# Scores of an attention block in pairs of float16 products, keys prepared one tile ahead, and a packed bias product in the feed-forward block

### What is the reference?

```python
kv_c = kv @ W_kvc
q_c = q @ W_dq
q_nope = (q_c @ W_uq); q_rope = rope(q_c @ W_qr)
k_nope = (kv_c @ W_uk); v = (kv_c @ W_uv); k_rope = rope(kv_c @ W_kr)
scores = (q_nope . k_nope + q_rope . k_rope) * scale
good = (k_ids <= seg) & (k_ids >= seg - 8)
attn = softmax(where(good, scores, -1e30))
x = x + (attn @ v) @ W_o

def bit_linear(x, w, b):          # rounded rows of x, ternary w
    gamma_x = clip(max(abs(x), axis=-1), 1e-5)
    x_dq = clip(round(x * 127 / gamma_x), -128, 127) * gamma_x / 127
    gamma_w = clip(mean(abs(w)), 1e-5)
    w_dq = clip(round(w / gamma_w), -1, 1) * gamma_w
    return x_dq @ w_dq.T + b
x = x + bit_linear(silu(bit_linear(n(x), gate)) * bit_linear(n(x), val), out)
```

### What was edited?

Each float32 query and key of the scores becomes an upper float16 part and a lower one scaled by 4096 (`LOW`). A head's two float32 products of 96 columns become three float16 products of 96 columns, and for each two heads three of 192 columns. The parts of the keys are made in a staging area during unit 2 of the tile before, and copied over in unit 3. The rotary halves lie so that the rotation takes two operations on 64 partitions instead of four on 32, and PE projects the rotary queries ahead of the latent ones. In the feed-forward block the four bias products of two chunks stand together, ahead of the weights, each on 32 rows of its own; chunks go in pairs, the hidden layer is transposed in two parts of eight instead of four of four, and the norm is taken two tiles ahead. The norm, the rounding and the first gate and value products of feed-forward tile 0 move into the last attention tile.

```diff
                 def scores(i, u):
...
-                        nc.tensor.matmul(o, ql[g % 2][:, hh, :], kwin[:, :], start=False, stop=False)
-                        mm = nc.tensor.matmul(o, qrt[g % 2][:, hh // 2, :], krz[:, hh % 2, :], start=False, stop=(j == HU - 1))
...
+                        for q, k in ((0, 0), (0, 1), (1, 2)):
+                            nc.tensor.matmul(o, q16[g % 2][:, q, hh, :], kk[:, k, :], start=False, stop=False)
+                        if j % 2:
+                            for q, k in ((0, 0), (0, 1), (1, 2)):
+                                mm = nc.tensor.matmul(bk[:, (j - 1) * KW:(j + 1) * KW], qr16[g % 2][:, q, hh // 2, :],
+                                                      kr3[:, k, :, :], start=False, stop=(j == HU - 1 and q == 1))
...
                 def ql_out(i, g):
...
+                    nc.scalar.activation(q16[g % 2][:, 0, :, :], latent, ACT.Identity, scale=qsc).then_inc(S["lat_hi"], 1)
+
+                def rope_high(i, g):
...
+                    act.wait_ge(S["rope_sum"], G + 1)
+                    wait(act, S["sc_done"], G - 1)
+                    nc.scalar.activation(qr16[g % 2][:, 0, :, :], tA[:, :, :], ACT.Identity, scale=1.0 / LOW).then_inc(S["rope_hi"], 1)
...
-                        p_high(U, u % 2)
                         if u == 0:
                             keys_out(i)
                         if not (first and u == 0):
                             ol_high(U - 1, (u - 1) % 2)
+                        p_high(U, u % 2)
...
+                def latent_low(i, g):
+
+                    G = i * NG + g
+                    dve.wait_ge(S["lat_hi"], G + 1)
+                    nc.vector.scalar_tensor_tensor(out=q16[g % 2][:, 1, :, :], in0=q16[g % 2][:, 0, :, :], scalar=lsc,
+                                                   in1=ps_qa[:, :].rearrange("p (h n) -> p h n", h=GH),
+                                                   op0=ALU.mult, op1=ALU.subtract).then_inc(S["ql_ready"], 1)
+
+                def rope_low(i, g):
+
+                    G = i * NG + g
+                    dve.wait_ge(S["rope_hi"], G + 1)
+                    nc.vector.scalar_tensor_tensor(out=qr16[g % 2][:, 1, :, :], in0=qr16[g % 2][:, 0, :, :], scalar=LOW, in1=tA[:, :, :],
+                                                   op0=ALU.mult, op1=ALU.subtract).then_inc(S["qr_ready"], 1)
...
-                    for q in range(4):
-                        here, there = slice(32 * q, 32 * q + 32), slice(32 * (q ^ 1), 32 * (q ^ 1) + 32)
+                    for here, there in ((slice(0, 64), slice(64, P)), (slice(64, P), slice(0, 64))):
...
-                        p_low(U, u % 2)
...
+                        if W == 1 and g < NG - 1:
+                            latent_low(i, g + 1)
+                            rope_low(i, g + 1)
+                        elif W == 1 and not last:
+                            latent_low(i + 1, 0)
+                            rope_low(i + 1, 0)
                         if not (first and u == 0):
                             latent_out(U - 1, (u - 1) % 2)
-                        if u == 0:
+                        p_low(U, u % 2)
...
+                        if u == 2 and W == 1 and not last:
+                            stage_keys(i + 1)
...
-            def gate_val(t, c):
-                C = t * FC + c
-                if c == 0:
+            def gate_val(t, pair):
+
+                C = t * FC + 2 * pair
+                if pair == 0:
                     pe.wait_ge(S["xqT_ready"], t + 1)
...
-                    nc.tensor.matmul(ps[c % 2][:, :], sxT, brow[:, n, c * 512:(c + 1) * 512],
-                                     start=False, stop=True).then_inc(S[done], 1)
...
+                wait(pe, S["s_ready"], C)
+                wait(pe, S["h_ready"], C)
+                for g in range(4):
+                    rows = slice(32 * g, 32 * g + 32)
+                    nc.tensor.matmul((ps_g, ps_v)[g % 2][g // 2][:, :], sxT[rows, :], brow[rows, pair, :], start=True, stop=False)
+                for half in range(2):
+                    c = 2 * pair + half
+                    for ps, w, done in ((ps_g, tern_g, "gate_ps"), (ps_v, tern_v, "val_ps")):
+                        for k in range(KD):
+                            mm = nc.tensor.matmul(ps[half][:, :], xqT[:, k, :], w[:, k, c * 512:(c + 1) * 512],
+                                                  start=False, stop=(k == KD - 1))
+                        mm.then_inc(S[done], 1)
...
                 U = T * NU
+                out_proj(U - 2, T - 1, NU - 2)
+                pe.wait_ge(scores_read, U)
+                pe.wait_ge(S["tern_done"], NM * WCH)
+                pe.wait_ge(S["brow_ld"], 16 * 24)
+                gate_val(0, 0)
                 turn_probs(U - 1)
                 pe.wait_ge(S["kv_ready"], T)
                 mix(U - 1, T - 1)
...
+                out_proj(U - 1, T - 1, NU - 1, ended=S["op_last"])
```

More of the change, by code:

```diff
@@ L41 @@
 NARROW = 96
+LOW = 4096.0
 NEG = -1e30
@@ L219, in key_windows @@
             return KB, KW, kwin, krz, kvwin, ol
+        halves = win[:, 0:2 * LK].bitcast(F16)
+        keys, staged = halves[:, 0:9 * NARROW], halves[:, 9 * NARROW:18 * NARROW]
+        kk, st_kk = (k[:, 0:3 * NARROW].rearrange("p (s k) -> p s k", s=3) for k in (keys, staged))
+        kr3, st_kr = (k[:, 3 * NARROW:].rearrange("p (s n k) -> p s n k", s=3, n=2) for k in (keys, staged))
+        factors = sb("factors", [P, 16])
+        um, iu, w1, w2, qsc, lsc, nkn, sexp, nsexp, i34, u1i, nk12 = (factors[:, n:n + 1] for n in range(12))
+        rk, rk4 = factors[:, 12:14], factors[:, 14:16]
         mask4 = sb("mask", [P, LK], BF16)
@@ L309, in _ @@
             pieces(0)
+            sp.wait_ge(S["brow_zero"], 1)
+            sp.wait_ge(S["bias_step"], 8)
+            for r, part in enumerate((0, 1, 2, 0, 1, 0)):
+                for g in range(4):
+                    half = slice(64 * (g // 2), 64 * (g // 2) + 64)
+                    sp.dma_start(brow[32 * g + r:32 * g + r + 1, :, :], bsplit[half, part, g % 2, :]).then_inc(S["brow_ld"], 16)
             with sp.Fori(WCH + 1, T - 1) as i:
@@ L441, in project @@
                     pe.wait_ge(S["qc_ready"], i + 1)
+                    wait(pe, S["rope_ab"], G)
+                    for j in range(GH // 2):
+                        c = g * GH // 2 + j
+                        o = ps_qb[:, j * P:(j + 1) * P]
+                        for w, q in ((0, 0), (0, 1), (1, 0)):
+                            nc.tensor.matmul(o, qr1[:, w, c, :], qcs[:, 0, q, :], start=(w + q == 0), stop=False)
+                        nc.tensor.matmul(o, qr2h[:, c, :], qcs[:, 1, 1, :], start=False, stop=False)
+                        mm = nc.tensor.matmul(o, qr2l[:, c % 4, :], qcs[:, 1 + c // 4, 0, :], start=False, stop=True)
+                    mm.then_inc(S["qr_done"], 1)
                     wait(pe, S["ql_ready"], G)
@@ L524, in tile @@
                                 latent_q(i + 1)
+                            if g == 2 and last:
+                                pe.wait_ge(S["kv_ready"], T)
+                                turn_xq(0)
                         if not (first and u == 0):
@@ L581, in turn_h @@
[L581 to L587, removed]
+                nc.tensor.transpose(ps_xt[:, 256:320].bitcast(BF16), sxs[:, :, :].rearrange("p g n -> p (g n)"),
+                                    identb[:, :]).then_inc(S["xt2"], 1)
@@ L588, in turn_h, with down @@
+            def turn_h(t, par):
+                for b in range(2):
+                    pe.wait_ge(S["hq_ready"], 2 * t + 1 + b)
+                    wait(pe, S["hqT_ready"], 2 * t - 1 + b)
+                    for k in range(8):
+                        mm = nc.tensor.transpose(ps_tr[b][:, :].bitcast(F16)[:, k * P:(k + 1) * P],
+                                                 h_low[par][:, (8 * b + k) * P:(8 * b + k + 1) * P], identh[:, :])
                     mm.then_inc(S["tr_done"], 1)
-            def down(t, pieces):
+            def down(t):
@@ L599, in ffn @@
             def ffn(t, par, first=False, last=False):
-                gate_val(t, 0)
+                if not first:
+                    gate_val(t, 0)
+                    turn_h(t - 1, 1 - par)
                 gate_val(t, 1)
[L602 to L609, removed]
@@ L612, in ffn @@
                 if not first:
-                    down(t - 1, range(FK // 2, FK))
+                    down(t - 1)
             pe.wait_ge(S["flag_ready"], 1)
             spread = pe.value_load(flag_i[0:1, 0:1], min_val=0, max_val=4 * T)
-            with pe.If(spread < 1):
+            with pe.If(spread > 0):
+                phase1(WMAX)
+            with pe.Else():
                 phase1(1)
[L619 to L623, removed]
+            pe.wait_ge(S["out_added"], T)
             ffn(0, 0, first=True)
@@ L651, in q_out, with square @@
                 nc.scalar.activation(csT[:, :, :], ps_prep[:, 2 * P:4 * P].rearrange("p (k n) -> p k n", k=2),
```

(144 more changed lines are left out.)

295 lines of the change are left out of this document (162 added, 133 removed).

### What does the profiler show before the change?

How to read it: one execution, slowest core, us unless ns; L and a number is a source line. 1 busy time by engine, 2 the same in 40 slices (tenths; PEclk the granted TensorE clock), 3 DMA queues, 4 the chain that set the end, 5 groups by cost and what they waited for, 6 DMA issues and landing times.

```text
span 864.6 us, 18377 instructions
## 1 busy us (share of the span) xinstructions
PE 801.6 (93%) x6273; PEld 535.7 (62%) x6298; DVE 569.6 (66%) x1508; ACT 531.4 (61%) x1239; POOL 205.8 (24%) x314
## 2 busy tenths in 40 slices
PE   4877699999999999899999999999869999999995
PEld 2444587787787787687787787787424454454542
DVE  6767656656656756566666666666546888878872
ACT  1567467667667667386686686686526556465562
POOL 2070213213213213123123123122201222222221
PEclk9968999999999999899999999999989999999999
DMA  9962020110220210111201101201000000000000
GB/s 338 374 187 87 7 75 12 74 73 8 78 73 7 78 73 7 72 30 57 73 27 58 73 24 61 73 27 54 16 3 13 13 24 24 12 24 12 24 25 25
DMA packets 21649, 51.74 MB, mean 60 GB/s; under 512 B 3952, under 2 KB 7152, under 8 KB 21488
## 3 DMA queue, kind: packets, MB, share of 16 engines
q1 hardware_dynamic: 18288, 40.84, 13.1%
q0 software_dynamic: 3328, 10.49, 3.8%
HBM read 47.08 MB, written 4.19 MB: 59 GB/s over the span
## 4 chain that ended last, share of the span: by engine, by line
PE 76%; DVE 10%; issue 4%; ACT 3%; POOL 3%; SPq 2%; DMA 1%; DVEq 0%; POOLq 0%; ACTq 0%
PE bank L506 15%; PE bank L575 12%; PE bank L595 6%; PE bank L477 6%; PE bank L476 6%; PE bank L447 5%; PE bank L495 4%; DVE tB L1240 3%; PE bank L578 3%; PE bank L484 3%; PE bank L456 2%; PE bank L382 2%; PE bank L471 2%; PE bank L586 2%; PE bank L421 2%
## 5 line engine op out<-in xcount | busy, mean ns | idle before, releaser
L506 PE MATMUL bank<-vo,win 128*128 128x512 f16 x768 | 177.3, 380 | 0.0
L958 POOL TENSOR_TENSOR qrt<-tA,tB 128x256 f32<-128x256 f32 x64 | 46.2, 722 | 413.3 <-DVE tB L1240 413.3
L575 PE MATMUL bank<-tern,stage 128*128 128x512 bf16 x489 | 130.2, 385 | 7.1 <-issue 5.2
L506 PEld LDWEIGHTS bank<-vo,win 128*128 128x128 f16 x768 | 75.1, 98 | 91.8 <-issue 1.8
L1259 DVE TENSOR_TENSOR psplit<-pr_all,psplit 128x384 f16<-128x384 f32 x64 | 35.7, 558 | 128.9 <-ACT psplit L755 128.9
L1240 DVE TENSOR_TENSOR tB<-bank,csT 32x256 f32<-32x256 f32 x256 | 107.6, 420 | 3.5
L477 PE MATMUL bank<-win,qrt 128*128 128x96 f32 x512 | 100.6, 279 | 0.0
L476 PE MATMUL bank<-win,ql 128*128 128x96 f32 x512 | 98.5, 275 | 0.0
L743 ACT COPY pt_sb<-bank 96x1024 f16<-96x1024 f16 x64 | 64.4, 1006 | 53.6 <-PE bank L484 53.6
L755 ACT CAST psplit<-pr_all 128x384 f16<-128x384 f32 x64 | 32.6, 509 | 95.2 <-POOL pr_all L976 95.2
L575 PEld LDWEIGHTS bank<-tern,stage 128*128 128x128 bf16 x512 | 49.3, 99 | 61.1 <-issue 8.9
(11 more groups left out here) (214 smaller groups left out, 1650.4 us busy)
## 6 DMA issues: line engine op xcount, KB each, us to landing
stage<-in_gate SPq DMA_DIRECT2D x16, 512.0 KB, 3.5
stage<-in_val SPq DMA_DIRECT2D x16, 512.0 KB, 4.3
stage<-in_outw SPq DMA_DIRECT2D x16, 512.0 KB, 5.2
vo<-in_ctxT SPq DMA_DIRECT2D x4, 1024.0 KB, 9.5
tern<-in_wo SPq DMA_DIRECT2D x1, 4096.0 KB, 22.3
stage<-in_uqT SPq DMA_DIRECT2D x1, 1536.0 KB, 13.1
x_all<-in_itok SPq DMA_DIRECT2D x1, 1024.0 KB, 4.4
win<-in_qr SPq DMA_DIRECT2D x1, 768.0 KB, 8.0
```

Source lines behind the costliest of these rows:

```text
L506: mm = nc.tensor.matmul(ps_out[:, :], ol[u % 2][:, q, j, :], vo[:, h, w, :], start=(h + w + q == 0), stop=(h == H - 1 and w == 1))
L575: nc.tensor.matmul(ps[c % 2][:, :], xqT[:, k, :], w[:, k, c * 512:(c + 1) * 512], start=(k == 0), stop=False)
```

### What were the times without the change?

| what | before |
| --- | --- |
| time, median of 3 runs | 864.62 us (864.58 to 866.11) |
| the profiled execution's own time | 866.52 us |
| its span | 864.6 us |
| mean granted TensorE clock | 0.972 of full speed |
| PE busy | 801.6 us (93%) |
| DVE busy | 569.6 us (66%) |
| ACT busy | 531.4 us (61%) |
| POOL busy | 205.8 us (24%) |
| the chain that ended last, by engine | PE 76%, DVE 10%, ACT 3%, POOL 3% |

### What was expected?

The prediction took TensorE to bound both the attention and feed-forward blocks. Gains and costs of 38 - 12 + 14 + 9 - 1 = 48 us gave 816 us, with 797 to 833 us in 8 of 10 cases.

### Did it help?

The kernel needs nearly the same time, 0.36% more.

The changed kernel takes 868.15 us (median of 5 runs, 867.1 to 868.91) beside 864.62 us for the kernel before in the same comparison: a ratio of 1.0036, 95% interval 1.0021 to 1.0052, so it is slower by some 3.5 us. The prediction was 816 us. The profiled execution has a span of 865.7 us beside 864.6 us, at a mean granted TensorE clock of 0.953 beside 0.972.

The account below looks back on a forecast made before the run.

Parts of the forecast that it names:

- TensorE bounds both blocks, and work taken from it counts: Late attention and feed-forward: TensorE busy 234.6 of 240 and 209.8 of 220 us; savings count until another engine's chain is longer.
- The scores free 0.6 us a unit, 38 us in all: Attention scores: float16 products take 1.17 us a unit instead of 1.75, freeing 38 us in 64 units.
- 12 us come back in waits, through the longer query path and ScalarE beside the ternary weights: Attention: about 0.8 us a tile lost in the first tiles, 1.5 in the ternary ones, 12 us after wins elsewhere.
- ScalarE delays the probabilities: Ternary-weight attention units: a rounding of 1.23 us stands ahead of the probabilities' copy on ScalarE, so probabilities come late.
- The bias products overlap, 14 us: Feed-forward: four bias products on separate rows overlap, saving 19 us of some 26; 14 us counted after possible waits.
- waits at the paired banks: Feed-forward: waits that may return 4 us of the 19 us saved by overlapping bias products.
- The boundary gives 9 us: Between attention and feed-forward: TensorE idles for 5.2 us and restarts slowly; the change gains 9 us there.
- The longer prologue costs 1 us: Start of the kernel, before the first scores: the longer prologue takes 1 us more.
- The way to the other side, some 885 us: Longer query and probability chains stop TensorE over 1.5 us every unit, bias products don't overlap: some 885 us; slower 0.04.

### Why was the prediction wrong?

The main cause of the measured outcome is the place of the next tile's key parts in VectorE's queue. The change makes them, 2.1 us of work, in unit 2 of each tile (the third of its four groups of heads) behind the probabilities' lower part. Behind them stand the lower part of the next tile's compressed queries (the input of the projection that makes each unit's queries), for which TensorE waits 2.3 us in each of 15 tiles (34.6 us in all), and the maximum of unit 3's scores, which holds up the rotary part that opens the next tile. With the key parts alone moved forward within unit 2, into 2.9 us in which VectorE had been idle, the kernel took 812.9 us instead of 868.2 us (864.6 us before the change), and the stretch from the first to the last scores fell from 531.9 to 477.4 us.

The cost has three parts, and they overlap. With only the compressed queries put ahead of the keys the kernel took 842.8 us: the wait at the projection went, and the one at the scores, for the rotary part behind the late maximum, grew from 5.9 to 28.1 us. With the wait kept but filled on TensorE with products without use it took 846.2 us: some 22 us of the loss are TensorE at half clock after the wait, where a product of 128 columns takes 0.11 us instead of 0.056. Only with both the compressed queries and the maximum early did the whole go.

Point by point:

- *TensorE bounds both blocks, and work taken from it counts.* Right as long as no wait forms. TensorE was busy for 16 us less in 240 us of late attention, and the attention grew all the same.
- *The scores free 0.6 us a unit, 38 us in all.* Mechanism right, size a little low: a unit's scores fell from 1.75 to 1.02 us, 0.73 us or 47 us over 64 units. A float16 product of 96 columns takes 0.043 us (six in 0.26 us), not the 0.056 us assumed from products of 128 columns; one of 192 columns takes the 0.083 us assumed.
- *12 us come back in waits, through the longer query path and ScalarE beside the ternary weights.* This is the step that failed. The prediction looked at the queries and the probabilities and left out the key parts, a new block of VectorE work once in each tile, which it put at nothing. The stretch from the first to the last scores lost 15.1 us instead of gaining: 46 us were freed in its 63 units, so 61 us came back. 54.5 of those 61 us are the place of the key parts; the rest is 6.6 us, so the 12 us charged for what was looked at were if anything too many.
- *ScalarE delays the probabilities.* Right, and small: TensorE's waits for the probabilities' lower part rose from 1.4 to 9.6 us in all. Slower exponentials, which the prediction did not have, cost more of ScalarE's time: with a constant as their scale, 337 instead of 427 ns each, the kernel took 859.9 us, 8 us less, for 23 us that ScalarE saved.
- *The bias products overlap, 14 us.* Right: four products on 32 rows each take 0.33 us until the next product starts, where four took some 0.86 us before (0.215 us each). From the first to the last output tile, 15 tiles, that is 16 us; 11.9 us arrived, and what took the other 4, for which the prediction had charged waits at the paired banks, was not separated from the other changes in this block.
- *The boundary gives 9 us.* It gave 9.4 us. Some 4.0 us of it (49.4 instead of 53.4 us from the last scores to the first output) come from the order of the two attention variants in the program: that order alone, changed in the kernel before, left its time at 864.2 us.
- *The longer prologue costs 1 us.* Wrong: 7.3 us. The order of the two variants takes 3.2 us of what the boundary gained back at the prologue's output products. Of the rest, 1.8 us stand ahead of the output products, where the copies of the latent keys start 3.6 us later (31.2 instead of 27.6 us) and the delay is partly made up again; and some 2.6 us are the last eight output products, with 0.9 us more of wait ahead of them and 5.4 instead of 3.7 us at a lower clock. What delays the copies stays open.
- *The way to the other side, some 885 us.* The prediction saw it in TensorE stopping in every unit by over 1.5 us, for longer query and probability chains. TensorE stopped by 2.3 us once in a tile, for the key parts. The sum doesn't come out either: 1.5 us in 64 units are 96 us, which with the other terms of the forecast gives some 910 us.

With the key parts in VectorE's idle time the kernel came within 4 us of the forecast of 816 us, but in part by luck: the scores gave some 9 us more than forecast and the other waits of the attention took 5 us less, while the prologue took 7 us more and the feed-forward block gave 2 us less. What the forecast lacked is not a price on TensorE but a reading of what stands ahead of each signal in the queue of the engine that gives it.

### What carries over to other kernels?

Work moved off the bounding engine has to be placed, not only counted: an engine that is idle a third of the time still runs its queue in order, and 2 us in front of a signal that the bounding engine waits for cost 3.6 us a tile here, while the same instructions a few lines earlier cost nothing that could be seen in TensorE's waits. When work is added to such an engine, look in its timeline for the longest idle stretch, place the work there, and put what feeds the bounding engine first. When a wait is found, read the clock behind it too, and after one delay is removed look for a second consumer of the same queue: with the compressed queries alone put first, 25 of the 55 us came back.

### What did the runs show of the hardware?

A wait of TensorE of 2.3 us a tile was followed by some 3.4 us at 1.2 GHz, half of its full clock: a product of 128 columns took 0.11 us instead of 0.056. The two stretches of the changed kernel before and after the projection's start at 466.2 us show the granted clock at 1.00 and then at a mean of 0.79 (third number from the end):

```profile
454.00:466.00 12.00, 9.55 (x101) 7.21 (x98) 7.75 (x22) 10.12 (x22) 2.43 (x4) 1.00 0.09 28
466.00:474.00 8.00, 7.78 (x68) 5.94 (x69) 4.94 (x13) 3.64 (x12) 1.50 (x2) 0.79 0.39 155
```

With the compressed queries put ahead of the key parts, TensorE waited 1.7 us in the tile looked at, for the rotary queries, and the mean clock over 100 to 600 us was 1.00. So one wait had a second price and the other, at another place and not much shorter, had none; that price is in no wait's row.

A scale read from a column in SBUF instead of a constant made an exponential of 128x96 take 427 instead of 337 ns, 90 ns each. The Trainium skill, ScalarE: Activation LUTs, section What ACT_TABLE_LOAD costs, puts about 93 ns on each such operand; the trace agrees.

The variant of the attention that is run, put behind the other in the program, made TensorE idle for 4.2 us at its first output product in the prologue, with nothing to wait for that the profile shows, and left 1.3 of 5 us of idle time at the end of the attention. The Trainium skill, Runtime: NRT & Kernel Launch, section Instruction fetch mechanics, says that a taken branch to a place that has not been fetched stops the engine until it is. The rows, which call the time "issue", fit this but don't name it.
